# A row scan's transposes on TensorE: as two of 64 rows each, one per row tile with a PSUM bank of its own

## The chip, the cores and the metric

One core of one Trainium2 chip runs the whole program. The metric is the device time of one execution in microseconds. An execution's span runs from its first to its last instruction; the time of the run is a little longer than the span.

## The reference, cut to what matters

The input x is 8 images of 512 x 512 pixels with 32 channels. Two layers follow each other; each adds to x a function of its group-normalised value.

```python
x = x + L0(gn(x))       # L0: rfft2, keep 32x32 modes, mix channels per mode, irfft2
x = x + L1(gn(x))       # L1: scan over the image rows

def step(carry, row):                     # conv_row: 5 taps along W, 32 -> 32 channels
    r = relu(conv_row(row + carry) + b)
    return (r, r)                         # r is carried to the next row, and is that row's output
```

The second layer is sequential: row t of all images needs the result of row t - 1.

## The kernel before

The program has two halves. The first, up to about 1.1 ms, computes the low modes of the first layer and ends in "row spectra", the modes after the inverse transform along H. The second is the row scan: for each of 512 image rows it finishes the first layer (the inverse DFT along W, plus x), normalises, runs one step of the recurrence and adds the result. The change lies in the scan alone.

**Layout.** The 8 images are two groups (g = 0, 1) of 4. In x1, the sum of the first layer, the 128 partitions hold pixel positions and the free dimension holds image and channel. The convolution wants channels on partitions: a pair of images fills 128 partitions as 2 images x 2 neighbouring pixels x 32 channels, with half of the partitions for each image. So each row is transposed on TensorE once on the way in (x1 to gx) and once on the way out (r to the output layout). The transposes of one kind are 128x128, four to a PSUM bank.

**PSUM banks.** ps[0] and ps[1]: inverse DFT, one a group. ps[2] and ps[3]: x1 transposes. ps[4] and ps[5]: convolution, one a group. ps[6] and ps[7]: r transposes, one a group.

**One step t of the scan, in program order on each engine** (inside a hardware loop of 16 steps an iteration, 30 iterations, with 16 steps unrolled ahead of it and 16 behind):
- TensorE: convolve(t) (line 564: 3 groups of taps (m) x 2 groups x 2 halves = 12 matmuls of 64x64 weights and 512 columns; each has two records in the trace), then transpose_r(t - 1) for both groups (line 577, 8 transposes), then the x1 transposes of row t + 5 for one pair of images and four rows (prep_t, transpose_x1, line 540, 8 transposes, even rows to ps[2], odd rows to ps[3]), then column_idft(t + 9) (line 527, 4 matmuls, two records each).
- VectorE: next_u(t) for both groups (line 910: max(conv, -b) + gx, the input of the next convolution), add_r(t - 1) for both groups (line 924: transposed r + x1 into the output rows), add_y(t + 9) (lines 899, 901, 902: inverse DFT + x into x1; group 1 in two instructions, since its odd rows are stored with the images in reverse order).
- ScalarE: relu(t) for both groups (line 678, after next_u of the same group), then normalise(t + 5) (line 687: two banks of transposed x1 into gx, one instruction a bank).
- SyncE, once per chunk of 4 rows: load_spectra (line 318), 8 loads of x (load_rows, line 323), 8 stores of output rows (store_chunk, line 330).

The convolution of a group at t + 1 waits for next_u (u_done) and relu (r_done) of that group at t. convolve writes the two halves of group 1 crosswise (`to = 64 * (half ^ g)`), so that the four matmuls of one tap sit in four different 64x64 quarters of the array. For this reason the images of group 1 change halves from row to row, which the reversed orders in the code undo.

**Semaphores that the text names:** u_done, r_done, conv_done count two a step (one a group); rt_done and out_done too; t_done and gx_done two a step (one a bank). x1_done counts add_y.

Of the kernel before, what the change touches and what calls it, by code (L numbers as in the profile page):

```python
# [23 lines left out]
ACT = mybir.ActivationFunctionType  # L24
AX = mybir.AxisListType

P = 128
# [70 lines left out]
def conv_preact_pair(nc, x, spec_w, conv_w, conv_b, tab, out):  # L98
# [3 lines left out]
    G = 2  # L102
# [27 lines left out]
    with ctx:  # L130
# [41 lines left out]
        x1 = [region(16 * s, 16).rearrange("p (g h q b n) -> p g h q b n", g=G, h=CH, q=2, b=BG) for s in range(4)]  # L172
# [40 lines left out]
        idft_begun, conv_begun = sem("idft_begun"), sem("conv_begun")  # L213
        y_done, x1_done, t_done, gx_done = sem("y_done"), sem("x1_done"), sem("t_done"), sem("gx_done")
# [9 lines left out]
        XT_USE = 16 * HH  # L224

# [16 lines left out]
        def _(sp):  # L242
# [83 lines left out]
            def store_chunk(c, c_slot):  # L326
                sp.wait_ge(out_done, 8 * c + 8)
                sp.wait_ge(norm1_ready, 1)
                for b in range(B):
                    sp.dma_start(out_rows[b, :, bass.ds(CH * c, CH), :], out_rows_sb[c_slot][:, b]  # L330
                                 ).then_inc(stored[c_slot], 16)

# [28 lines left out]
            for s in range(2):  # L361
                sp.wait_ge(stored[s], 128 * (CHUNKS // 2))
# [33 lines left out]
        def _(pe):  # L396
# [135 lines left out]
            def transpose_x1(n, slot, pair, k):  # L532
                wait(pe, gx_done, 2 * (n - 1) + k + 1)
                g, a = divmod(pair, 2)
                if k == 1 and g == 1:
                    a = 1 - a
                for h in range(k, CH, 2):
                    for qh in range(2):
                        at = P * (2 * (h // 2) + qh)
                        last = nc.tensor.transpose(ps[2 + k][:, at:at + P],  # L540
                                                   x1[slot][:, g, h, qh, 2 * a:2 * a + 2, :].rearrange("p b n -> p (b n)"),
                                                   ident)
                last.then_inc(t_done, 1)
# [24 lines left out]

            def transpose_r(t, t_slot, g):
                pe.wait_ge(r_done, 2 * t + g + 1)  # L570
                wait(pe, out_done, 2 * (t - 1) + g + 1)
                order = -1 if g == 1 and t_slot % 2 == 0 else 1
                bank = ps[6 + g][:, :].rearrange("p (a b q n) -> p a b q n", a=2, b=2, q=2)
                for a in range(2):
                    for qh in range(2):
                        at = P * (2 * a + qh)
                        last = nc.tensor.transpose(bank[:, a, ::order, qh, :], r[g][t_slot % 2][:, at:at + P], ident)  # L577
                last.then_inc(rt_done, 1)

            def prep_t(n, s):  # L580
                slot, pair = s // 4, s % 4
                if pair == 0:
                    pe.wait_ge(x1_done, 2 * n + 8)
                for k in range(2):
                    transpose_x1(n, slot % 4, pair, k)
# [8 lines left out]
            def steps(it):  # L594

                known = isinstance(it, int)
                for s in range(STEPS):
                    t = STEPS * it + s
                    slot, q = (s + 9) // 4, (s + 9) % 4
                    convolve(t)  # L600
                    if not (known and t == 0):
                        for g in range(G):
                            transpose_r(t - 1, s + STEPS - 1, g)
                    if not (known and t + 5 >= H):
                        prep_t(t + 5, s + 5)
                    if not (known and t + 9 >= H):
                        column_idft(t + 9, 4 * it + slot, slot, q)
# [11 lines left out]
        def _(act):  # L619
# [51 lines left out]
            def relu(t, t_slot, g):  # L671
# [5 lines left out]
                wait(act, rt_done, 2 * (t - 2) + g + 1)  # L677
                nc.scalar.activation(r[g][t_slot % 2], ps[4 + g][:, :], ACT.Relu, bias=bias[:, 0:1]).then_inc(r_done, 1)  # L678

            def normalise(n, s):  # L680
# [3 lines left out]
                for k in range(2):  # L684
                    x = 1 if k == 1 and pair >= 2 else 0
                    act.wait_ge(t_done, 2 * n + k + 1)
                    nc.scalar.activation(gx[slot % 2][:, pair, k::2], ps[2 + k][:, :].rearrange("p (h n) -> p h n", h=2),  # L687
                                         ACT.Identity, scale=norm[:, 0, x, pair:pair + 1],
                                         bias=norm[:, 1, x, pair:pair + 1]).then_inc(gx_done, 1)
# [22 lines left out]
        def _(dve):  # L712
# [177 lines left out]
            def add_y(n, s, it, g):  # L890
# [5 lines left out]
                dst = x1[slot % 4][:, g, :, q // 2, :, C * (q % 2):C * (q % 2) + C]  # L896
# [18 lines left out]
            def add_r(t, s, it, g):  # L915
                slot, row = s // 4, s % 4
                if row == 0 and g == 0:
                    wait(dve, stored[slot % 2], 128 * (slot // 2) + 256 * it)
                dve.wait_ge(rt_done, 2 * t + g + 1)
                order = -1 if g == 1 and row % 2 == 1 else 1  # L920
                v = x1[slot % 4][:, g, row, :, ::order, :]
                dst = out_rows_sb[slot % 2][:, BG * g:BG * (g + 1), row, :].rearrange("p b (q n) -> p q b n", q=2)
                bank = ps[6 + g][:, :].rearrange("p (b q n) -> p q b n", b=BG, q=2)
# [59 lines left out]
```

## Time and profile before

| | us |
|---|---|
| median of 3 runs (3950.15 to 3959.2) | 3953.46 |
| the profiled execution | 3956.14 |
| its span | 3954.5 |
| TensorE matmul busy | 3669.4 (93%), 29964 records |
| TensorE weight loads busy | 1879.8 (48%) |
| VectorE busy | 2545.4 (64%) |
| ScalarE busy | 1932.7 (49%) |
| granted TensorE clock, mean | 0.961 of full speed |
| DMA | 891.95 MB, mean 226 GB/s |

The profile has a page of sums and a trace that can be asked. In the chain of work that ended last TensorE has 80% of the span: line 564 has 34%, line 577 13%, line 527 13%, line 540 11%. "PE" is the matmul side of TensorE, "PEld" its weight loads, which run beside matmuls; DVE is VectorE, ACT ScalarE, SPq the DMA issues of SyncE. A matmul's recorded duration includes its way through the array, so matmuls that follow each other overlap in the records, and what one costs is the distance from start to start. In a timeline, rows of one kind that follow closely are merged (x8: eight of them), with the start of the first and the length of all. Times in windows and timelines count from the start of the span.

### The profile page before, as it was taken

The page shows a single profiled execution, that of the slowest core. Times are in us where ns is not written, and L with a number is a line of the kernel's source. Part 1 is how long each engine was busy: PE and PEld are TensorE (multiplying, and loading weights), DVE is VectorE, ACT ScalarE, POOL GpSimd, SP SyncE. Part 2 cuts the span into 40 slices and gives each one's busy share as a digit, 9 for nine tenths or more (in the row PEclk, how much of TensorE's full clock was granted, in tenths as well). Part 3 has the DMA queues.
Part 4 walks back from the last instruction along what each step waited for, and adds up shares of the span by engine and source line. Part 5 has one row for each costly group of instructions (what it writes and reads, how often), then busy time and mean ns, then how long its engine had stood idle before and what let it go on. Part 6 is the DMA issues. An engine that isn't in the chain of part 4 may idle for free.

```text
span 3954.5 us, 89342 instructions
## 1 busy us (share of the span) xinstructions
PE 3669.4 (93%) x29964; PEld 1879.8 (48%) x29964; DVE 2545.4 (64%) x4789; ACT 1932.7 (49%) x3588; POOL 56.5 (1%) x96
## 2 busy tenths in 40 slices
PE   6889888837669999999999999999999999999998
PEld 2333333336635555555555555555555555555554
DVE  4555555507247777777777777777777777777775
ACT  4555555444434444444444444444444444444444
POOL 1000000100000000000000000000000000000000
PEclk9999999958879999999999999999999999999999
DMA  9999899946877777777777777777777777777674
GB/s 364 367 367 374 351 368 361 269 66 143 183 203 206 202 204 202 204 201 204 201 205 201 204 201 205 201 205 200 205 200 206 200 206 200 206 199 207 199 204 128
DMA packets 1275410, 891.95 MB, mean 226 GB/s; under 512 B 109872, under 2 KB 1223984, under 8 KB 1242288
## 3 DMA queue, kind: packets, MB, share of 16 engines
q1 hardware_dynamic: 1272192, 887.02, 74.2%
q0 software_dynamic: 3120, 3.76, 0.3%
q8 instruction: 45, 0.74, 0.1%
q14 instruction: 53, 0.43, 0.0%
HBM read 584.43 MB, written 306.18 MB: 225 GB/s over the span
## 4 chain that ended last, share of the span: by engine, by line
PE 80%; DMA 12%; SPq 5%; DVE 2%; issue 1%; ACT 0%; ACTq 0%; DVEq 0%
PE ps L564 34%; PE ps L577 13%; PE ps L527 13%; PE ps L540 11%; DMA arena<-in_x_dram 10%; PE ps L410 7%; SPq L289 1%; SPq L305 1%; SPq L254 1%; SPq L323 1%; PE ps L482 1%; PE ps L499 1%; DMA row_spectra<-arena 1%; DVE arena L758 1%; PE ps L433 0%
## 5 line engine op out<-in xcount | busy, mean ns | idle before, releaser
L564 PE MATMUL ps<-arena,conv_w 64*64 64x512 f32 x12288 | 1417.1, 588 | 1.5 <-issue 1.0
L678 ACT ACTIVATE arena<-ps,bias 128x512 f32<-128x512 f32 x1024 | 688.3, 688 | 1437.6 <-DVE arena L910 1435.3
L910 DVE SCALAR_TENSOR_TENSOR arena<-ps,neg_bias,arena 128x512 f32<-128x512 f32 x1022 | 720.2, 746 | 639.2 <-PE ps L564 639.2
L564 PEld LDWEIGHTS ps<-arena,conv_w 64*64 64x64 f32 x12288 | 481.4, 132 | 839.5 <-issue 834.5
L687 ACT ACTIVATE arena<-ps,norm 128x512 f32<-128x512 f32 x1024 | 738.1, 775 | 52.4 <-PE ps L540 52.3
L924 DVE TENSOR_TENSOR arena<-ps,arena 128x512 f32<-128x512 f32 x1024 | 654.2, 680 | 3.3 <-PE ps L577 3.3
L577 PEld LDWEIGHTS ps<-tables,arena 128*128 128x128 f32 x4096 | 438.4, 141 | 416.6 <-issue 415.9
L527 PE MATMUL ps<-arena,tables 64*64 64x512 f32 x4096 | 562.2, 619 | 37.7 <-DVE arena L902 35.0
L410 PE MATMUL ps<-arena,tables 128*64 128x512 f32 x2048 | 493.1, 634 | 110.8 <-DMA arena<-in_x_dram 110.8
L632 ACT ACTIVATE arena<-arena 128x512 f32<-128x512 f32 x640 | 409.3, 645 | 323.7 <-DMA arena<-in_x_dram 317.3
L577 PE MATMUL ps<-tables,arena 128*128 128x128 f32 x4096 | 559.5, 280 | 0.4 <-DVE arena L924 0.4
L540 PE MATMUL ps<-tables,arena 128*128 128x128 f32 x4096 | 532.9, 273 | 0.0
L899 DVE TENSOR_TENSOR arena<-ps,arena 128x512 f32<-128x512 f32 x512 | 354.3, 692 | 199.3 <-PE ps L527 165.7
L540 PEld LDWEIGHTS ps<-tables,arena 128*128 128x128 f32 x4096 | 464.7, 141 | 6.5 <-issue 4.8
L410 PEld LDWEIGHTS ps<-arena,tables 128*64 128x64 f32 x2048 | 160.1, 146 | 409.7 <-issue 380.0
L753 DVE SCALAR_TENSOR_TENSOR arena<-arena 128x512 f32<-128x512 f32 x384 | 241.4, 692 | 113.5 <-DMA arena<-in_x_dram 113.1
L499 PE MATMUL ps<-tables,arena 128*128 128x256 f32 x512 | 141.7, 441 | 83.9 <-DVE arena L822 37.8
L758 DVE COPY arena<-ps 128x512 f32<-128x512 f32 x128 | 88.5, 691 | 194.3 <-PE ps L410 194.3
L901 DVE TENSOR_TENSOR arena<-ps,arena 128x256 f32<-128x256 f32 x512 | 212.1, 414 | 0.0
L902 DVE TENSOR_TENSOR arena<-ps,arena 128x256 f32<-128x256 f32 x512 | 212.0, 414 | 0.0
L499 PEld LDWEIGHTS ps<-tables,arena 128*128 128x128 f32 x512 | 126.1, 312 | 99.5 <-DVE arena L822 38.4
L527 PEld LDWEIGHTS ps<-arena,tables 64*64 64x64 f32 x4096 | 107.2, 132 | 128.9 <-issue 128.9
(69 smaller groups left out, 899.6 us busy)
## 6 DMA issues: line engine op xcount, KB each, us to landing
arena<-in_x_dram SPq DMA_DIRECT2D x256, 1024.0 KB, 9.1
arena<-in_x_dram SPq DMA_DIRECT2D x1024, 256.0 KB, 4.4
out_dram<-arena SPq DMA_DIRECT2D x1024, 256.0 KB, 3.5
row_spectra<-arena SPq DMA_DIRECT2D x16, 2048.0 KB, 22.2
arena<-row_spectra SPq DMA_DIRECT2D x128, 256.0 KB, 3.5
arena<-in_L_conv_W_dram SPq DMA_DIRECT2D x32, 128.0 KB, 4.5
arena<-modes_out SPq DMA_DIRECT2D x32, 128.0 KB, 4.2
modes_out<-arena SPq DMA_DIRECT2D x8, 256.0 KB, 6.2
```

The lines of the kernel that those rows point to most:

```text
L410: last = nc.tensor.matmul(ps[(2 * i + blk) % 4][64 * half:64 * half + 64, :], dft_h[:, hh, :], tile[i % 2][:, hh, at:at + BANK], start=(hh ...
L499: nc.tensor.matmul(ps[n % 4][:, 0:VH], LV[i % 2][:, :, d], idft_h[:, VH * half:VH * (half + 1)], start=True, stop=True).then_inc(v_done, 1)
L527: ins = nc.tensor.matmul(ps[g][64 * half:64 * half + 64, :], idft_w[rows, at:at + 64], Vc[slot % 4][rows, :], start=True, stop=True)
L540: last = nc.tensor.transpose(ps[2 + k][:, at:at + P], x1[slot][:, g, h, qh, 2 * a:2 * a + 2, :].rearrange("p b n -> p (b n)"), ident)
L564: last = nc.tensor.matmul(ps[4 + g][to:to + 64, :], conv[rows, m, :], moving(g, m)[rows], start=(m == 0), stop=(m == 2))
L577: last = nc.tensor.transpose(bank[:, a, ::order, qh, :], r[g][t_slot % 2][:, at:at + P], ident)
L632: ins = nc.scalar.activation(squares_act[g % 2], flat[:, :, 2 * g:2 * g + 2], ACT.Square, accum_out=sq[:, bass.ds(at, 1)])
L678: nc.scalar.activation(r[g][t_slot % 2], ps[4 + g][:, :], ACT.Relu, bias=bias[:, 0:1]).then_inc(r_done, 1)
L687: nc.scalar.activation(gx[slot % 2][:, pair, k::2], ps[2 + k][:, :].rearrange("p (h n) -> p h n", h=2), ACT.Identity, scale=norm[:, 0, x, ...
L899: nc.vector.tensor_tensor(dst, y, src, ALU.add).then_inc(x1_done, 1)
L910: nc.vector.scalar_tensor_tensor(u[g][:, :, :, 1:P + 1], ps[4 + g][:, :].rearrange("p (a q j) -> p a q j", a=2, q=2), neg_bias[:, 0:1], gx ...
L924: nc.vector.tensor_tensor(dst, bank, v, ALU.add).then_inc(out_done, 1)
```

## The change

The two kinds of transposes in the scan are cut along the rows of the array.

- Each 128x128 transpose is now two: rows 0 to 63 and rows 64 to 127 of the source, each with all 128 columns as weights and a 64x64 piece of the identity as the moving operand. The output of each has 128 partitions and 64 columns. Row half jh of x1 goes to ps[2 + jh]; for r, row half `half` goes to bank ps[6 + (half ^ g)], crosswise for group 1.
- A bank of x1 transposes therefore holds all four rows for half of the pixel positions. normalise reads it with two instructions for pairs of group 0 (one a bank) and with four for pairs of group 1 (rows 0, 2 and rows 1, 3 have their images in different order, so their scale differs). t_done counts one a step.
- The x1 tile has its dimensions in another order, and the images of group 1 stay in the order in which they are held until they are stored: store_chunk writes them with two DMAs each, for even and for odd rows, 12 DMAs a chunk in place of 8.
- add_r works on one bank (every second held image of both groups) in place of one group, and waits for the transposes of both groups.
- Order on TensorE: transpose_r of group 0, x1 transposes, transpose_r of group 1, inverse DFT. Before, both groups of r came first. Group 1 waits for group 0's transposes to be complete (rt_first). The x1 transposes wait for both normalise of the step before at once, and relu waits for both groups' r transposes of two steps before. Three semaphore increments that nobody waits for (t_begun, rt_begun) are added.

```diff
-        x1 = [... .rearrange("p (g h q b n) -> p g h q b n", g=G, h=CH, q=2, b=BG) for s in range(4)]
+        x1 = [... .rearrange("p (h q g b n) -> p h q g b n", h=CH, q=2, g=G, b=BG) for s in range(4)]
...
-                for b in range(B):
+                for b in range(BG):
                     sp.dma_start(out_rows[b, :, bass.ds(CH * c, CH), :], out_rows_sb[c_slot][:, b]
                                  ).then_inc(stored[c_slot], 16)
+                for b in range(BG, B):
+                    for odd in range(2):
+                        held = 3 * BG - 1 - b if odd else b
+                        sp.dma_start(out_rows[b, :, bass.ds(CH * c + odd, CH // 2, 2), :],
+                                     out_rows_sb[c_slot][:, held, odd::2]).then_inc(stored[c_slot], 16)
...
-            def transpose_x1(n, slot, pair, k):
-                wait(pe, gx_done, 2 * (n - 1) + k + 1)
+            def transpose_x1(n, slot, pair):
+                wait(pe, gx_done, 2 * n)
+                pe.sem_inc(t_begun, 1)
                 g, a = divmod(pair, 2)
-                if k == 1 and g == 1:
-                    a = 1 - a
-                for h in range(k, CH, 2):
+                for h in range(CH):
+                    held = 1 - a if g == 1 and h % 2 == 1 else a
                     for qh in range(2):
-                        at = P * (2 * (h // 2) + qh)
-                        last = nc.tensor.transpose(ps[2 + k][:, at:at + P],
-                                                   x1[slot][:, g, h, qh, 2 * a:2 * a + 2, :].rearrange("p b n -> p (b n)"),
-                                                   ident)
+                        at = 64 * (2 * h + qh)
+                        for jh in range(2):
+                            rows = slice(64 * jh, 64 * jh + 64)
+                            v = x1[slot][rows, h, qh, g, 2 * held:2 * held + 2, :].rearrange("p b n -> p (b n)")
+                            last = nc.tensor.transpose(ps[2 + jh][:, at:at + 64], v, ident[rows, rows])
                 last.then_inc(t_done, 1)
...
             def transpose_r(t, t_slot, g):
                 pe.wait_ge(r_done, 2 * t + g + 1)
-                wait(pe, out_done, 2 * (t - 1) + g + 1)
-                order = -1 if g == 1 and t_slot % 2 == 0 else 1
-                bank = ps[6 + g][:, :].rearrange("p (a b q n) -> p a b q n", a=2, b=2, q=2)
+                if g == 0:
+                    wait(pe, out_done, 2 * t)
+                else:
+                    pe.wait_ge(rt_first, t + 1)
+                pe.sem_inc(rt_begun, 1)
                 for a in range(2):
+                    held = 1 - a if g == 1 and t_slot % 2 == 1 else a
                     for qh in range(2):
                         at = P * (2 * a + qh)
-                        last = nc.tensor.transpose(bank[:, a, ::order, qh, :], r[g][t_slot % 2][:, at:at + P], ident)
-                last.then_inc(rt_done, 1)
+                        to = 64 * (2 * (2 * g + held) + qh)
+                        for bank in range(2):
+                            half = bank ^ g
+                            rows = slice(64 * half, 64 * half + 64)
+                            last = nc.tensor.transpose(ps[6 + bank][:, to:to + 64], r[g][t_slot % 2][rows, at:at + P],
+                                                       ident[rows, rows])
+                last.then_inc(rt_first if g == 0 else rt_done, 1)
...
                     convolve(t)
                     if not (known and t == 0):
-                        for g in range(G):
-                            transpose_r(t - 1, s + STEPS - 1, g)
+                        transpose_r(t - 1, s + STEPS - 1, 0)
                     if not (known and t + 5 >= H):
                         prep_t(t + 5, s + 5)
+                    if not (known and t == 0):
+                        transpose_r(t - 1, s + STEPS - 1, 1)
...
-                wait(act, rt_done, 2 * (t - 2) + g + 1)
+                wait(act, rt_done, t - 1)
...
-                for k in range(2):
-                    x = 1 if k == 1 and pair >= 2 else 0
-                    act.wait_ge(t_done, 2 * n + k + 1)
-                    nc.scalar.activation(gx[slot % 2][:, pair, k::2], ...)
+                act.wait_ge(t_done, n + 1)
+                for jh in range(2):
+                    to = gx[slot % 2][:, pair].rearrange("p h (q j) -> p h q j", q=2)[:, :, :, 64 * jh:64 * jh + 64]
+                    bank = ps[2 + jh][:, :].rearrange("p (h q j) -> p h q j", h=CH, q=2)
+                    if pair < 2:
+                        nc.scalar.activation(to.rearrange("p h q j -> p (h q) j"), ...)
+                    else:
+                        for x in range(2):
+                            ins = nc.scalar.activation(to[:, x::2], bank[:, x::2], ACT.Identity, ...)
...
-            def add_r(t, s, it, g):
+            def add_r(t, s, it, k):
...
-                dve.wait_ge(rt_done, 2 * t + g + 1)
-                order = -1 if g == 1 and row % 2 == 1 else 1
-                v = x1[slot % 4][:, g, row, :, ::order, :]
-                dst = out_rows_sb[slot % 2][:, BG * g:BG * (g + 1), row, :].rearrange("p b (q n) -> p q b n", q=2)
-                bank = ps[6 + g][:, :].rearrange("p (b q n) -> p q b n", b=BG, q=2)
+                dve.wait_ge(rt_done, t + 1)
+                v = x1[slot % 4][:, row].rearrange("p q g (a b) n -> p (g a) b q n", b=2)[:, :, k]
+                dst = out_rows_sb[slot % 2][:, k::2, row, :].rearrange("p b (q n) -> p b q n", q=2)
+                bank = ps[6 + k][:, :].rearrange("p (b q n) -> p b q n", b=BG, q=2)
```

## Rows read from the trace of the kernel before

**Rows 1.** Busy time by stretch: PE, PEld, VectorE, ScalarE, GpSimd, granted clock, DMA share, GB/s
```profile
1150.00:3890.00 2740.00, 2740.00 (x23936) 1432.49 (x23932) 1972.67 (x3490) 1338.03 (x1995) 0.00 (x0) 1.00 0.71 202
```

**Rows 2.** Timeline of PE, one step: start us, length us, engine, line, operation, shapes, count
```profile
2401.08 2.76 PE L564 MATMUL ps<-arena,conv_w 64*64 64x512 f32 x24
2403.77 1.09 PE L577 MATMUL ps<-tables,arena 128*128 128x128 f32 x8
2404.70 1.04 PE L540 MATMUL ps<-tables,arena 128*128 128x128 f32 x8
2405.67 1.09 PE L527 MATMUL ps<-arena,tables 64*64 64x512 f32 x8
2406.58 1.04 PE L564 MATMUL ps<-arena,conv_w 64*64 64x512 f32 x8
```

**Rows 3.** Timeline of PEld, same step: loads of convolution and inverse DFT
```profile
2401.09 0.15 PEld L564 LDWEIGHTS ps<-arena,conv_w 64*64 64x64 f32 x4 [0.26 <-issue]
...
2405.67 0.21 PEld L527 LDWEIGHTS ps<-arena,tables 64*64 64x64 f32 x8 [0.17 <-issue]
```

**Rows 4.** First r transposes, two narrow windows; durations by line, ns min/median/max
```profile
2403.83 0.25 PEld L577 LDWEIGHTS ps<-tables,arena 128*128 128x128 f32 x2
...
2403.94 0.25 PEld L577 LDWEIGHTS ps<-tables,arena 128*128 128x128 f32 x2
...
L577 PEld LDWEIGHTS ps<-tables,arena x8: 138/141/143, 2403.8 to 2404.5; 128*128 128x128 f32 x8
L577 PE MATMUL ps<-tables,arena x8: 272/273/327, 2403.8 to 2404.6; 128*128 128x128 f32 x8
```

**Rows 5.** Timeline of VectorE and ScalarE in the same step
```profile
2403.88 1.41 DVE L910 SCALAR_TENSOR_TENSOR arena<-ps,neg_bias,arena 128x512 f32<-128x512 f32 x2 [1.21 <-PE ps L564]
2405.21 1.28 DVE L924 TENSOR_TENSOR arena<-ps,arena 128x512 f32<-128x512 f32 x2
...
2407.75 0.41 DVE L902 TENSOR_TENSOR arena<-ps,arena 128x256 f32<-128x256 f32 x1
...
2404.74 1.35 ACT L678 ACTIVATE arena<-ps,bias 128x512 f32<-128x512 f32 x2 [2.81 <-DVE arena L910]
2405.99 1.44 ACT L687 ACTIVATE arena<-ps,norm 128x512 f32<-128x512 f32 x2
```

**Rows 6.** Timeline of PE where the inverse DFT has ended, last steps of the scan
```profile
3901.37 2.76 PE L564 MATMUL ps<-arena,conv_w 64*64 64x512 f32 x24
...
3905.95 3.24 PE L564 MATMUL ps<-arena,conv_w 64*64 64x512 f32 x24
3909.12 1.09 PE L577 MATMUL ps<-tables,arena 128*128 128x128 f32 x8
...
3911.02 2.81 PE L564 MATMUL ps<-arena,conv_w 64*64 64x512 f32 x24
...
3915.66 3.24 PE L564 MATMUL ps<-arena,conv_w 64*64 64x512 f32 x24
```

**Rows 7.** Timeline of PEld in the convolution that starts at 3905.95
```profile
3905.95 0.19 PEld L564 LDWEIGHTS ps<-arena,conv_w 64*64 64x64 f32 x4 [0.17 <-issue]
3906.37 0.22 PEld L564 LDWEIGHTS ps<-arena,conv_w 64*64 64x64 f32 x6 [0.22 <-issue]
```

**Rows 8.** Timeline of VectorE and ScalarE ahead of that convolution
```profile
3904.17 1.41 DVE L910 SCALAR_TENSOR_TENSOR arena<-ps,neg_bias,arena 128x512 f32<-128x512 f32 x2 [1.22 <-PE ps L564]
...
3904.95 1.35 ACT L678 ACTIVATE arena<-ps,bias 128x512 f32<-128x512 f32 x2 [2.81 <-DVE arena L910]
```

**Rows 9.** Durations by line, ns min/median/max: nearest rows of the first half
```profile
L668 ACT ACTIVATE arena<-ps x192: 597/624/792, 875.6 to 1077.2; 128x256 f32<-128x256 f32 x192
...
L507 PEld LDWEIGHTS ps<-R,tables x2: 183/184/186, 1003.1 to 1003.2; 64*128 64x128 f32 x2
```

**Rows 10.** Timeline of the DMA issues of SyncE over one chunk
```profile
2417.66 5.98 SPq L330 DMA_DIRECT2D out_dram<-arena  x8
...
2430.32 4.69 SPq L323 DMA_DIRECT2D arena<-in_x_dram  x8
```

More of the change, by code:

```diff
@@ L169, in conv_preact_pair @@
         x_in = [region(64 + 16 * s, 16).rearrange("p (b h n) -> p b h n", b=B, h=CH) for s in range(2)]
-        x1 = [region(16 * s, 16).rearrange("p (g h q b n) -> p g h q b n", g=G, h=CH, q=2, b=BG) for s in range(4)]
+        x1 = [region(16 * s, 16).rearrange("p (h q g b n) -> p h q g b n", h=CH, q=2, g=G, b=BG) for s in range(4)]
         out_rows_sb = [region(149 + 16 * s, 16).rearrange("p (b h n) -> p b h n", b=B, h=CH) for s in range(2)]
@@ L213, in conv_preact_pair @@
         idft_begun, conv_begun = sem("idft_begun"), sem("conv_begun")
+        t_begun, rt_begun, rt_first = sem("t_begun"), sem("rt_begun"), sem("rt_first")
         y_done, x1_done, t_done, gx_done = sem("y_done"), sem("x1_done"), sem("t_done"), sem("gx_done")
@@ L224, in conv_preact_pair @@
         XT_USE = 16 * HH
+        STORED = 16 * (BG + 2 * BG)
         def turn_modes(eng, b, written, count, read):
@@ L361, in _ @@
             for s in range(2):
-                sp.wait_ge(stored[s], 128 * (CHUNKS // 2))
+                sp.wait_ge(stored[s], STORED * (CHUNKS // 2))
         @block.gpsimd
@@ L583, in prep_t @@
                     pe.wait_ge(x1_done, 2 * n + 8)
-                for k in range(2):
-                    transpose_x1(n, slot % 4, pair, k)
+                transpose_x1(n, slot % 4, pair)
             pe.wait_ge(v_copied_act, V_ACT * 8)
@@ L683, in normalise @@
                     wait(act, u_done, 2 * n - 8)
-                for k in range(2):
-                    x = 1 if k == 1 and pair >= 2 else 0
-                    act.wait_ge(t_done, 2 * n + k + 1)
-                    nc.scalar.activation(gx[slot % 2][:, pair, k::2], ps[2 + k][:, :].rearrange("p (h n) -> p h n", h=2),
-                                         ACT.Identity, scale=norm[:, 0, x, pair:pair + 1],
-                                         bias=norm[:, 1, x, pair:pair + 1]).then_inc(gx_done, 1)
+                act.wait_ge(t_done, n + 1)
[3 more added lines that the diff above has]
+                    if pair < 2:
+                        nc.scalar.activation(to.rearrange("p h q j -> p (h q) j"), bank.rearrange("p h q j -> p (h q) j"),
+                                             ACT.Identity, scale=norm[:, 0, 0, pair:pair + 1],
+                                             bias=norm[:, 1, 0, pair:pair + 1]).then_inc(gx_done, 1)
+                    else:
+                        for x in range(2):
+                            ins = nc.scalar.activation(to[:, x::2], bank[:, x::2], ACT.Identity,
+                                                       scale=norm[:, 0, x, pair:pair + 1], bias=norm[:, 1, x, pair:pair + 1])
+                        ins.then_inc(gx_done, 1)
             act.wait_ge(norm1_ready, 1)
@@ L895, in add_y @@
                 src = x_in[slot % 2][:, BG * g:BG * (g + 1), :, C * q:C * (q + 1)].rearrange("p b h c -> p h b c")
-                dst = x1[slot % 4][:, g, :, q // 2, :, C * (q % 2):C * (q % 2) + C]
+                dst = x1[slot % 4][:, :, q // 2, g, :, C * (q % 2):C * (q % 2) + C]
                 y = ps[g][:, :].rearrange("p (b h c) -> p h b c", b=BG, h=CH)
@@ L913, in next_u @@
                     ALU.max, ALU.add).then_inc(u_done, 1)
-            def add_r(t, s, it, g):
+            def add_r(t, s, it, k):
                 slot, row = s // 4, s % 4
-                if row == 0 and g == 0:
-                    wait(dve, stored[slot % 2], 128 * (slot // 2) + 256 * it)
-                dve.wait_ge(rt_done, 2 * t + g + 1)
-                order = -1 if g == 1 and row % 2 == 1 else 1
-                v = x1[slot % 4][:, g, row, :, ::order, :]
-                dst = out_rows_sb[slot % 2][:, BG * g:BG * (g + 1), row, :].rearrange("p b (q n) -> p q b n", q=2)
-                bank = ps[6 + g][:, :].rearrange("p (b q n) -> p q b n", b=BG, q=2)
+                if row == 0 and k == 0:
+                    wait(dve, stored[slot % 2], STORED * (slot // 2) + 2 * STORED * it)
+                dve.wait_ge(rt_done, t + 1)
+                v = x1[slot % 4][:, row].rearrange("p q g (a b) n -> p (g a) b q n", b=2)[:, :, k]
+                dst = out_rows_sb[slot % 2][:, k::2, row, :].rearrange("p b (q n) -> p b q n", q=2)
+                bank = ps[6 + k][:, :].rearrange("p (b q n) -> p b q n", b=BG, q=2)
                 nc.vector.tensor_tensor(dst, bank, v, ALU.add).then_inc(out_done, 1)
```

## The prediction

> **What bounds the kernel now.** I read the windows first. Over the row scan, some 2.8 ms of the 3954.5 us, TensorE is busy in every microsecond at a granted clock of 1.00, and VectorE and ScalarE are not [rows 1]. So I took one step of the scan apart on TensorE [rows 2]. The convolution of step t starts at 2401.08, the next at 2406.58: a step is 5.50 us (from 2401.08 to 3901.37 [rows 2, 6] there are 273 steps, 5.4955 us each). The convolution takes 2.69 us to the first r transpose, the 8 r transposes 0.93, the 8 x1 transposes 0.97, and the inverse DFT 0.91 us. The 16 transposes with what they cost at their edges are thus 1.90 us, a third of a step.
>
> What does one transpose cost? Weight loads of two successive transposes start 0.11 us apart (2403.83, 2403.94), and so do the matmuls behind them; the first matmul of the group is recorded 327 ns long, the others 273 [rows 4]. The difference, 0.054 us, is the first weight load, which nothing hides; all later ones run beside the matmul before. So a transpose is 0.109 us of streaming 128 identity columns (0.93 less 0.054, over 8), and 16 are 1.75 us. The other 0.15 us of the 1.90 is that first load and about 0.10 us before the 64x64 matmuls can start. A step is then 3.75 us that the change does not touch, plus 16 transposes.
>
> Next to it runs the recurrence, off the path today [rows 5]. VectorE starts the two next_u at 2403.88, ScalarE the two relus at 2404.74; the second relu ends at 2406.09, and group 1 of the next convolution may begin only then, since relu reads the bank that it overwrites. TensorE gets there at 2406.58, so this chain has 0.49 us to spare. The question of this case is what happens when TensorE's own work shrinks by more than that.
>
> **What the end of the scan shows.** The last nine steps have no inverse DFT (all columns are done), so TensorE's work is 0.86 us less there, almost exactly what I expect of the change. Convolutions start at 3901.37, 3905.95, 3911.02, 3915.66 [rows 6]: steps of 4.58, 5.07 and 4.64 us. The short step is TensorE's work alone. In the long one the weight loads show why: 4 loads at 3905.95 belong to group 0, and the rest come as 6 at 3906.37 [rows 7], when relu 1 is done. Group 0 starts early, group 1 late, the convolution is drawn out (3905.95 to 3909.12, 3.17 in place of 2.69 us), but group 0 also ends early, so next_u and relu begin early and the chain wins back in one step what it lost in the other. As a rule: with W for TensorE's own work and C for the chain from a group 0 start to the next group 1 start, two steps take W + C, a step (W + C)/2. Here W = 4.64, C = 5.07, mean 4.85 us. These steps are unrolled; in the loop the same chain, next_u start to relu end, is 2406.09 - 2403.88 = 2.21 us [rows 5] against 2.13 (3906.30 - 3904.17) here [rows 8], so C in the loop is 5.15.
>
> **The change, part by part.**
> 1. Transposes. Each 128x128 one becomes two, of 64 rows and 128 columns of weights with 64 identity columns. Per pair: streaming is half of 0.109, 0.055 us, if the two row tiles run side by side; each load is still of 128 columns, 0.054 us. Do row tiles run side by side? In the convolution 4 loads of four 64x64 tiles lie within 0.15 us; in the inverse DFT all 8 loads take 0.21 us [rows 3]. Two of those tiles share their columns and differ in rows, and write the same partitions of different banks, as the new pairs do. So I take loads and streams of a pair as parallel, and 0.057 us a pair (0.054 to 0.055 and 2 or 3 ns of start). 16 pairs: 0.91 us; W = 3.75 + 0.91 = 4.66 us. Lower bound 0.053 a pair; upper bounds below, with the rivals. The only row of a 64-row, 128-column load is line 507's, 184 ns against 141 ns for a transpose's [rows 4, 9]; it is not a transpose's load, but it could mean 0.043 us more, 0.10 a pair.
> 2. Step length. In the loop (4.66 + 5.15)/2 = 4.905 us, a gain of 0.590 us over 480 steps: 283 us. The 22 unrolled steps with all their work go to (4.66 + 5.07)/2 = 4.865: 14 us. The last nine gain about 0.4 (with x1 transposes) and 0.2 us: 3 us. Sum 300 us. Nearly half of the 0.84 us that TensorE sheds is lost to the chain.
> 3. New waits on TensorE. r's group 1 waits for group 0's transposes to complete (rt_first), with the inverse DFT queued behind it. Between the two stand the x1 transposes, 8 pairs or 0.46 us; the last of group 0 completes about 0.3 us after it starts (one transpose lasts 273 ns [rows 4]), so this costs nothing; without that cover it would be some 0.2 us a step, 0.1 after halving. The x1 transposes now wait for both normalise of the step before: ScalarE ends them 1.4 us after relu [rows 5], long before. The three added semaphore increments are issued ahead of execution. Zero.
> 4. ScalarE. In half of the steps normalise becomes four instructions of 256 in place of two of 512. Nearest row: 624 ns for a 256 of ScalarE in an earlier stage [rows 9]. That is an upper bound, 4 x 0.62 = 2.5 us against 1.44 [rows 5]; the lower one is 1.44, that halves cost half. It comes behind relu 1: 2405.99 + 2.5 = 2408.5, while the next relu starts about 4.9 us after 2404.74. Hidden, 0; what it costs without cover would be 1 us in each second step.
> 5. VectorE. add_r and add_y change only which slots they walk, in runs of the same length; 0. add_r now waits for both groups' transposes. It starts 1.33 us after next_u today [rows 5]; both groups will be there about 1.1 us after it, 1.5 in a step where group 1 is late. The add_y are done at 2408.16 [rows 5] and the next next_u comes a step after 2403.88, at about 2409.4: 1.2 us of slack, about 0.6 left at the new step. 0.
> 6. SyncE and DMA. 12 stores a chunk in place of 8. The 8 take 5.98 us, the loads 4.69 [rows 10]; with 0.75 for each added one that is 14.3 us of issue (the spectra load with it) in a chunk of 19.6. DMA share rises from 0.71 [rows 1] to 0.80. Rows loaded at 2430.32 are used more than four steps later. 0.
>
> The profiled execution took 3956.14 us, its span 3954.5, the median 3953.46, so 3954.5 - 300 in the span is **3654 us** in the median.
>
> **Rivals.**
> - *Chain in full.* The stagger does not carry over with the inverse DFT in between, and each step takes C: 5.15 us, a gain of 0.35 x 512 = 177 us, 3776. Against it: the end of the scan, where the mean was held. Chance 0.05.
> - *Load and stream of a row tile in turn.* Then a pair is 0.054 + 0.055 = 0.109 us, what a whole transpose takes now: no change, 3951 (W above C, so W rules). The same comes out if a 64-row transpose needs two passes, as the convolution's 12 matmuls need 24 records [rows 2]. Against it: today's loads of all 128 rows do start while the matmul before them runs [rows 4]. Chance 0.06.
>   The Trainium skill ("TensorE: Matmul & The Clock Gate", Part 3, The mechanism) states the rule behind this rival, that a weight load overlaps with a matmul in flight only when their row groups differ; the trace does not agree, the loads at 2403.83 and 2403.94 share all rows with the matmuls in flight, and by the rule today's 16 transposes would take 16 x 0.163 = 2.6 us where they take 1.75.
> - *Two row tiles take turns* at 128-column loads: 2 x 0.057 = 0.114 us a pair, W = 5.57, 0.08 us a step more: **slower**, 3954 + 38 = 3992. It decides from 0.109 us a pair on. For it: no row shows two 128-column loads of different row tiles together, and line 507's load is long. Against it: 64-column loads on shared columns do not take turns [rows 3]. With exposed loads on top it would be 0.2 us a pair and over 4600. Chance 0.09.
> - *In between*, a pair of 0.065 to 0.10 us, from 3690 to 3880. Chance 0.06.
>
> **How the numbers follow.** Main case 0.74, its own range 3600 to 3690: 8 ns a step for each ns of a pair is 4.1 us, so 0.053 gives 3638; C of 5.07 also in the loop takes 20 more, a drain at the edges that is 0.1 shorter 25 more; 0.065 a pair gives 3687. The range adds the chain in full and most of the in-between: 3600 to 3780. Faster by over 0.2% (8 us, about what a measurement of this kernel can tell from no change): 0.74 + 0.05 + 0.06 = 0.85; within 0.2%: 0.06; slower: 0.09.
>
> **What would show it.** In the profile after: from the first r transpose to the first inverse DFT matmul 1.06 us in place of 1.90; 8192 transposes each on two lines; convolution starts that alternate between about 4.66 and 5.15 us, or lie at 4.9 with group 1 late by a quarter of a microsecond; split groups of convolution loads as in [rows 7], now all through the scan; VectorE idle in a step about 0.6 us less a step. I am wrong if the transposes still take 1.9 us (tiles in turn), or if they shrink and steps stay at 5.15 (no stagger), or if TensorE stands between its x1 and r transposes (rt_first) or VectorE has no idle time left.

## The result and the profile after

The changed kernel takes 3822.65 us (median of 4 runs, 3813.58 to 3833.48) against 3951.81 before: a ratio of 0.967, interval 0.964 to 0.971. It is faster by 3.3%, 129 us. The forecast was 3654 us, 300 us less than before, with a range that ended at 3780.

From the page of the profile, four of the scan's groups (line, engine, operation, count | busy us, mean ns | idle before and its releaser), and the instruction queue in the list of DMA queues:

```profile
q8 instruction: 369, 6.05, 0.7%
...
L573 PE MATMUL ps<-arena,conv_w 64*64 64x512 f32 x12288 | 1563.5, 610 | 105.3 <-issue 105.2
...
L712 ACT ACTIVATE arena<-ps,norm 128x256 f32<-128x256 f32 x1024 | 492.4, 568 | 2.8 <-PE ps L551 2.8
L594 PE MATMUL ps<-tables,arena 64*128 64x64 f32 x8192 | 449.6, 229 | 2.6 <-issue 2.0
...
L551 PE MATMUL ps<-tables,arena 64*128 64x64 f32 x8192 | 340.2, 223 | 2.4 <-issue 2.0
```

Lines have moved: 573 is the convolution, 594 the r transposes, 551 the x1 transposes, 534 the inverse DFT, 935 next_u, 948 add_r, 696 relu, 707 and 712 normalise. Each kind of transposes has the 8192 records that were forecast. New is that TensorE is idle for 105 us ahead of the convolution for "issue", that is, for nothing that the profile shows as awaited (before: 1.5 us in all), and that queue q8, which carries instructions, moved 369 packets. The same two lines of the page before:

```profile
q8 instruction: 45, 0.74, 0.1%
...
L564 PE MATMUL ps<-arena,conv_w 64*64 64x512 f32 x12288 | 1417.1, 588 | 1.5 <-issue 1.0
```

One step inside an iteration of the loop and the start of the next, timeline of PE (the view of [rows 2]):

```profile
2404.32 2.88 PE L573 MATMUL ps<-arena,conv_w 64*64 64x512 f32 x24
2407.13 0.46 PE L594 MATMUL ps<-tables,arena 64*128 64x64 f32 x8
2407.43 0.66 PE L551 MATMUL ps<-tables,arena 64*128 64x64 f32 x16
2407.93 0.41 PE L594 MATMUL ps<-tables,arena 64*128 64x64 f32 x8
2408.27 1.09 PE L534 MATMUL ps<-arena,tables 64*64 64x512 f32 x8
2409.18 2.97 PE L573 MATMUL ps<-arena,conv_w 64*64 64x512 f32 x24
```

From the first r transpose to the inverse DFT there are 1.14 us in place of 1.90, and the step takes 4.86 us in place of 5.50. Over the whole scan the distances from convolution to convolution are in most steps 4.74 and 5.07 us in turn, or near them. Their mean inside the iterations is 4.93 us; 4.905 was forecast. Then the same view some steps earlier, where the loop jumps back, with the windows of that stretch (PE, PEld, VectorE, ScalarE, GpSimd busy, granted clock, DMA share, GB/s):

```profile
2387.52 2.76 PE L573 MATMUL ps<-arena,conv_w 64*64 64x512 f32 x24
...
2391.36 1.09 PE L534 MATMUL ps<-arena,tables 64*64 64x512 f32 x8
2396.74 5.60 PE L573 MATMUL ps<-arena,conv_w 64*64 64x512 f32 x24 [4.30 <-issue]
2402.27 0.46 PE L594 MATMUL ps<-tables,arena 64*128 64x64 f32 x8
```

```profile
2391.00:2396.70 5.70, 1.45 (x22) 0.49 (x18) 3.27 (x7) 2.68 (x4) 0.00 (x0) 0.88 0.90 245
2396.70:2402.20 5.50, 5.46 (x24) 2.74 (x24) 0.03 (x1) 0.00 (x0) 0.00 (x0) 0.51 0.44 123
2402.20:2404.30 2.10, 2.10 (x42) 1.43 (x42) 2.10 (x4) 1.27 (x3) 0.00 (x0) 1.00 0.04 8
```

The inverse DFT is over at 2392.45, ScalarE's last instruction before the convolution ends at 2393.87 and VectorE's at 2394.27, so neither is waited for, and TensorE stands still for 4.30 us. The idle stretch then costs a second time: the granted clock is at 0.51, the lower of its two levels (1.2 in place of 2.4 GHz), and the convolution takes 5.53 us (2396.74 to 2402.27) in place of 2.69. The loop of 30 iterations jumps back 29 times. At each of the 29 places there is one step of 7.7 to 9.4 us and behind it one of 5.2 to 7.8, and nowhere else in the loop.

### The profile page after: what moved, and what is told of

Its sections match the earlier page's. It is cut to its first block, busy times and chain, and to the rows that moved or that the text cites. A ratio compares the mean times of both kernels' runs of the same rounds, so it can differ in the third digit from the quotient of the medians.

```text
span 3828.5 us, 107527 instructions
## 1 busy us (share of the span) xinstructions
PE 3432.3 (90%) x38156; PEld 1780.0 (46%) x38156; DVE 2521.6 (66%) x4789; ACT 2053.6 (54%) x4100; POOL 56.4 (1%) x96
## 3 DMA queue, kind: packets, MB, share of 16 engines
q8 instruction: 369, 6.05, 0.7%
## 4 chain that ended last, share of the span: by engine, by line
PE 74%; DMA 12%; SPq 6%; issue 5%; DVE 2%; ACT 1%; DVEq 0%; ACTq 0%
PE ps L573 39%; PE ps L534 13%; DMA arena<-in_x_dram 11%; PE ps L594 8%; PE ps L417 7%; PE ps L551 6%; SPq L291 1%; SPq L307 1%; SPq L256 1%; PE ps L506 1%; SPq L325 1%; SPq L268 1%; PE ps L489 1%; DMA row_spectra<-arena 1%; DVE arena L935 1%
## 5 line engine op out<-in xcount | busy, mean ns | idle before, releaser
L573 PE MATMUL ps<-arena,conv_w 64*64 64x512 f32 x12288 | 1563.5, 610 | 105.3 <-issue 105.2
L573 PEld LDWEIGHTS ps<-arena,conv_w 64*64 64x64 f32 x12288 | 718.6, 135 | 844.3 <-issue 783.2
L594 PEld LDWEIGHTS ps<-tables,arena 64*128 64x128 f32 x8192 | 336.3, 139 | 432.2 <-issue 432.1
L712 ACT ACTIVATE arena<-ps,norm 128x256 f32<-128x256 f32 x1024 | 492.4, 568 | 2.8 <-PE ps L551 2.8
L594 PE MATMUL ps<-tables,arena 64*128 64x64 f32 x8192 | 449.6, 229 | 2.6 <-issue 2.0
L707 ACT ACTIVATE arena<-ps,norm 128x512 f32<-128x512 f32 x512 | 368.5, 774 | 50.8 <-PE ps L551 50.8
L551 PE MATMUL ps<-tables,arena 64*128 64x64 f32 x8192 | 340.2, 223 | 2.4 <-issue 2.0
L551 PEld LDWEIGHTS ps<-tables,arena 64*128 64x128 f32 x8192 | 297.2, 139 | 9.2 <-issue 9.2
L506 PEld LDWEIGHTS ps<-tables,arena 128*128 128x128 f32 x512 | 125.4, 311 | 98.7 <-DVE arena L847 38.0
```

The source lines that it names most:

```text
L551: last = nc.tensor.transpose(ps[2 + jh][:, at:at + 64], v, ident[rows, rows])
L573: last = nc.tensor.matmul(ps[4 + g][to:to + 64, :], conv[rows, m, :], moving(g, m)[rows], start=(m == 0), stop=(m == 2))
L594: last = nc.tensor.transpose(ps[6 + bank][:, to:to + 64], r[g][t_slot % 2][rows, at:at + P], ident[rows, rows])
L707: nc.scalar.activation(to.rearrange("p h q j -> p (h q) j"), bank.rearrange("p h q j -> p (h q) j"), ACT.Identity, scale=norm[:, 0, 0, pai ...
L712: ins = nc.scalar.activation(to[:, x::2], bank[:, x::2], ACT.Identity, scale=norm[:, 0, x, pair:pair + 1], bias=norm[:, 1, x, pair:pair + 1])
```

## The experiments

**Theory A:** TensorE's loop body has grown from 1698 to 2221 recorded instructions an iteration (1024 loads and 1024 matmuls of them, where it was 768 and 768), no longer stays in the engine's instruction memory, and each jump back waits for code. **Theory B:** it is work at the boundary that has to do with the new waits or stores. **Theory C:** the steps are longer all over.

**1. TensorE's scan written out, no jump back.**

```diff
-            steps(0)
-            with pe.Fori(1, H // STEPS - 1) as it:
-                steps(it)
-            steps(H // STEPS - 1)
+            for it in range(H // STEPS):
+                steps(it)
```

> The changed kernel with TensorE's scan written out, all 32 x 16 steps in line and no backward jump on that engine; nothing else is touched. Theory A (the loop body of TensorE, 2221 recorded instructions an iteration where it was 1698, no longer stays in its instruction memory, so every jump back waits for code): the two long steps of each iteration (7.7 to 9.4 and 5.2 to 7.8 us) go, 30 x 5.8 us = 174 us, to about 3650. Theory B (the steps are long through work at the boundary that has to do with the new waits or the four added stores): long steps stay wherever a chunk or an iteration of the other engines begins, 3800 or more. Theory C (the new steps are longer all over): steps of 4.9 us are seen already, so no change, 3823.

Measured: 3663.24 us, ratio to the kernel before 0.929 (0.927 to 0.930). The long steps are gone: TensorE is never idle over 2450 us of the scan, and the clock holds (windows, and a pair of steps on PE):

```profile
1150.00:3600.00 2450.00, 2450.00 (x31820) 1259.64 (x31816) 1944.90 (x3482) 1452.11 (x2486) 0.00 (x0) 1.00 0.79 227
```

```profile
2400.89 3.08 PE L573 MATMUL ps<-arena,conv_w 64*64 64x512 f32 x24
...
2405.95 2.78 PE L573 MATMUL ps<-arena,conv_w 64*64 64x512 f32 x24
...
2410.71 0.61 PE L573 MATMUL ps<-arena,conv_w 64*64 64x512 f32 x2
```

Steps of 5.06 and 4.76 us, a long and a short convolution in turn. Written out, the change is worth 284 us (3946.93 for the kernel before in the same series); writing out alone, in the kernel before, is worth nothing (3948.56 us, the control at the end). C falls; A stands. B is not excluded yet, since the register work at the boundary is gone too.

**2 to 5. The kernel before, with a longer loop body.** Only semaphore increments that nobody reads, n = 32, 16, 4 and 8 a step:

```diff
                         column_idft(t + 9, 4 * it + slot, slot, q)
+                    if not known:
+                        for _ in range(n):
+                            pe.sem_inc(pad, 1)
```

> The kernel before, with 32 increments of a semaphore that nobody reads behind each step's inverse DFT on TensorE, inside the loop only: 1698 + 512 = 2210 instructions an iteration, as many as the changed kernel has. The increments are 51 ns each and stand where TensorE's instruction stream is some 1.5 us ahead of the array. Theory A: two long steps an iteration appear in a kernel whose transposes and waits are those of before, 30 x 5.8 = 174 us more, about 4125. Theory B: no change, 3952. If the increments themselves cost time, every step is longer, not two of sixteen.

> The same with 16 increments a step, 1698 + 256 = 1954 instructions an iteration. The Trainium skill (Runtime: NRT & Kernel Launch, Instruction fetch mechanics) gives TensorE room for 2048 instructions. Theory A with that size: no change, 3952. If the limit is lower, or if it is the increments that cost, it is slower by 100 us and more.

> The kernel before with 4 increments a step in the loop: 1698 + 64 = 1762 recorded instructions an iteration. An increment has a pitch of 151 ns in the kernel with 16 of them; four are 0.6 us, less than the 1.5 us that TensorE's instruction stream is ahead, so the steps themselves stay at 5.50 us. If the body must fit into 7 of the 16 KB blocks (1792 instructions), this one still fits: 3947, no long steps. If the limit is nearer to 1698, two long steps an iteration, about 3947 + 30 x 5.5 = 4110.

> The same with 8 increments a step: 1826 recorded instructions, 1.2 us of increments, still below the 1.5 us. With a limit of 7 blocks two long steps an iteration appear while the other steps stay at 5.50 us, about 4110. If the limit is 1954 or just below, 3947.

| increments a step | recorded instructions an iteration | time, us | ratio (interval) | steps inside an iteration | jumps back with long steps |
|---|---|---|---|---|---|
| 0 (before) | 1698 | | 1 | 5.50 | 0 of 29 |
| 4 | 1762 | 4089.48 | 1.035 (1.033 to 1.037) | 5.50 | 21 of 29 |
| 8 | 1826 | 4175.48 | 1.057 (1.055 to 1.058) | 5.50 | 29 of 29 |
| 16 | 1954 | 4586.92 | 1.163 (1.161 to 1.165) | 6.3 to 6.6 | 29 of 29 |
| 32 | 2210 | 6363.59 | 1.612 (1.609 to 1.614) | 10.1 to 10.7 | 29 of 29 |

The first two of these four missed: with 16 and 32 increments every step is longer. An increment is recorded as 51 ns, but in the trace of the kernel with 16 they follow each other at 151 ns, so 16 take 2.4 us, more than the instruction stream is ahead of the array. So I ran 4 and 8, which are covered, and they are the clean ones: the steps inside an iteration are 5.50 us as before, and only the two at a jump are long. TensorE's matmul side waits ahead of the convolution (us in total, times, longest), with 4 and with 8 increments:

```profile
PE ps L565 <- issue: 83.2, 22, 5.2
...
PE ps L565 <- issue: 141.1, 30, 5.8
```

Both missed in size. With 8 a jump costs (4175.48 - 3953.42) / 29 = 7.7 us, where 5.5 was expected. With 4 a jump that stalls costs 6.5 us, and 8 of the 29 pass with steps of 5.50 us: 1762 instructions lie at the edge of what is held. The kernel with 8, PE:

```profile
2440.37 2.76 PE L565 MATMUL ps<-arena,conv_w 64*64 64x512 f32 x24
2445.86 2.76 PE L565 MATMUL ps<-arena,conv_w 64*64 64x512 f32 x24
2456.24 5.14 PE L565 MATMUL ps<-arena,conv_w 64*64 64x512 f32 x24 [4.70 <-issue]
2464.12 2.76 PE L565 MATMUL ps<-arena,conv_w 64*64 64x512 f32 x24
```

The steps here are 10.38 and 7.88 us, in a kernel with the transposes, waits and stores of before. This excludes B. With 1698 recorded instructions no jump stalls, with 1762 most do and with 1826 all: the kernel before stood right below the limit. The record counts instructions well enough for this: written out, the changed kernel has 65 instruction packets more than the kernel before (293 and 228) for 524 more recorded instructions in each of the 32 stretches of 16 steps, 258 to a packet.

The Trainium skill ("Runtime: NRT & Kernel Launch", Instruction fetch mechanics) says that TensorE's instruction memory holds 128 KiB, 2048 instructions, that it is refilled in blocks of 16 KiB, and that a taken branch to a target outside of a window of two such blocks stalls for a fetch. The block size agrees (6.05 MB in 369 packets are 16.4 KB each), and so does the stall at a jump back. The sizes do not: a body of 1762 stalls though it is below 2048, and the body of 1698 does not stall though it is far longer than two blocks. By 2048 the kernels with 4, 8 and 16 increments would have kept their time at the jump; the measurement decides.

**6. Half as many jumps.** The changed kernel with 32 steps in the loop body.

```diff
-            with pe.Fori(1, H // STEPS - 1) as it:
-                steps(it)
+            with pe.Fori(0, (H // STEPS - 2) // 2) as two:
+                for half in range(2):
+                    steps(2 * two + (half + 1))
```

> The changed kernel with 32 steps in TensorE's loop body and 15 jumps back in place of 30 (some 4400 instructions an iteration). Theory A (each jump back to code that is no longer held waits for it, 5.3 us a jump by 3823 - 3663 over 30): half of the stalls, 3663 + 15 x 5.3 = 3743, with two long steps every 32. If what counts is the amount of code fetched and not the jump, it stays near 3823, since as much code passes. If it is work at a chunk's or an iteration's boundary of the other engines (theory B), two long steps stay every 16.

Measured: 3745.99 us, ratio 0.950 (0.948 to 0.951), 3 us from the expectation. Long steps stand at every 32nd step only, 14 times, though the loops of the other engines still turn every 16 steps; that is against B once more. The 14 jumps cost 83 us over the written-out kernel, 5.9 each; the 29 of the changed kernel cost 159, 5.5 each. (The expectations count 30 and 15 jumps, one too many.) The price is paid per jump and not per byte of code: the instruction packets hardly change, 325 for 369.

**7 and 8. Half of the change:** r transposes, stores and layout as before, only the x1 transposes and normalise as in the changed kernel; once in the loop, once with TensorE written out.

```diff
-                for k in range(2):
-                    transpose_x1(n, slot % 4, pair, k)
+                transpose_x1(n, slot % 4, pair)
```

> The kernel before, its loop kept, with only the x1 transposes split into row tiles and normalise with them: 1698 + 256 = 1954 recorded instructions an iteration, without the increments of the padded kernel. TensorE's own work of a step is 3.75 + 8 x 0.109 + 8 x 0.057 = 5.08 us, the chain 5.15, the mean 5.11, without stalls 3952 - 0.385 x 490 = 3763. If the room is 2048 instructions as recorded, 3763 and no long steps. If the limit lies between 1698 and 1954, as the long steps of the kernel with 16 increments say, 30 stalls of some 5 us come on top: about 3915.

> The same half of the change with TensorE's scan written out. By every theory of the stalls they are gone; what is tested is the step: (5.08 + 5.15) / 2 = 5.11 us, 3763. Linear in the split transposes, without the halving by the chain, it would be half of the way of the full change: (3947 + 3663) / 2 = 3805.

Measured: 3998.79 us in the loop, ratio 1.013 (1.011 to 1.015), 1.3% slower than before, and 3828.87 written out, 0.970 (0.969 to 0.972). The difference, 170 us, is 5.9 us a jump. This loop body is longer by loads and matmuls and not by many increments, and it stalls at all 29 jumps too. Both are some 66 to 84 us above what I expected, for another reason. PE, written out:

```profile
2403.17 1.09 PE L579 MATMUL ps<-tables,arena 128*128 128x128 f32 x8
2404.20 0.71 PE L544 MATMUL ps<-tables,arena 64*128 64x64 f32 x16
2404.84 1.09 PE L528 MATMUL ps<-arena,tables 64*64 64x512 f32 x8
2405.75 0.61 PE L566 MATMUL ps<-arena,conv_w 64*64 64x512 f32 x4
```

The 8 full r transposes now take 1.03 us up to the next kind, where they took 0.93: going from 128-row to 64-row transposes costs an edge of 0.10 us. The 8 pairs of x1 take 0.64 us where they take 0.50 between r transposes of their own kind; that part of this is the first load, which nothing covers (0.05 us by [rows 4]), is an estimate. TensorE's own work comes to 5.26 us, above the chain, so the step is 5.26 and not a mean. The full change has no such edge, as both kinds are of 64 rows.

**9. No early start.** The written-out changed kernel; group 0 of the convolution also waits for group 1's next_u and relu.

```diff
-                pe.wait_ge(u_done, 2 * t + 1)
-                wait(pe, r_done, 2 * t - 1)
+                pe.wait_ge(u_done, 2 * t + 2)
+                wait(pe, r_done, 2 * t)
```

> The written-out changed kernel in which group 0 of the convolution also waits for next_u and relu of group 1, so that no group can start early. Theory of the stagger (a step is the mean of TensorE's own work W and the chain C, 4.74 and 5.07 us in the trace): without it each step takes the chain in full, about 5.1 us, 3663 + 0.2 x 500 = 3763, with no alternation of step lengths. If the alternation were an accident and the mean set by something else, no change, 3663.

Measured: 3752.22 us, ratio 0.951 (0.949 to 0.952). The alternation is gone, each step takes the chain (PE), in three of four steps 5.07 us and in the fourth 5.15 to 5.18:

```profile
2401.20 2.95 PE L573 MATMUL ps<-arena,conv_w 64*64 64x512 f32 x24
...
2406.26 2.95 PE L573 MATMUL ps<-arena,conv_w 64*64 64x512 f32 x24
...
2411.33 3.04 PE L573 MATMUL ps<-arena,conv_w 64*64 64x512 f32 x24
```

These are steps of 5.06 and 5.07 us. The early start of group 0 is worth 89 us of the 284.

**10. Neighbours of the same row tile.** The written-out changed kernel; in each block of transposes first all of one tile, then all of the other.

```diff
-                for h in range(CH):
-                    held = ...
-                    for qh in range(2):
-                        at = 64 * (2 * h + qh)
-                        for jh in range(2):
+                for jh in range(2):
+                    for h in range(CH):
+                        held = ...
+                        for qh in range(2):
+                            at = 64 * (2 * h + qh)
```

(and in transpose_r the loop over the banks outermost)

> The written-out changed kernel with the same 32 transposes a step in another order: in each block all of one row tile, then all of the other, so that neighbours in the queue are of the same tile. If the gain is that neighbouring matmuls of different row tiles run beside each other, it is lost: 0.057 us for each of 32, W = 3.75 + 1.82 = 5.57 us, above the chain, 3663 + 0.66 x 500 = about 3995. If the array takes from its queue whatever tile is free, blocks of 8 and 4 overlap across their order and it stays near 3663.

Measured: 3752.74 us, ratio 0.952 (0.950 to 0.954): neither of the two. PE:

```profile
2403.85 0.47 PE L594 MATMUL ps<-tables,arena 64*128 64x64 f32 x8
2404.15 0.96 PE L551 MATMUL ps<-tables,arena 64*128 64x64 f32 x16
2404.95 0.47 PE L594 MATMUL ps<-tables,arena 64*128 64x64 f32 x8
2405.35 1.09 PE L534 MATMUL ps<-arena,tables 64*64 64x512 f32 x8
```

The first block, 4 and 4, still takes 0.30 us, as when they alternate. Transposes of one tile start 0.062 us apart in this trace, so eight in turn would take 0.50: the second tile's four run beside the first's although they are behind them in the queue. (The records do not name the tile; this is read from the times.) The block of 8 and 8 takes 0.80 in place of 0.50, and the last block of 4 and 4 0.40 in place of 0.34, so there the overlap is only partial. All transposes take 1.50 us in place of 1.14, TensorE's own work reaches 5.10 us, and the step with it. So the two row tiles do run side by side, and neighbours in the queue should alternate.

**11. VectorE and ScalarE written out too** (the same edit as in the first experiment, on their loops).

> The written-out changed kernel with VectorE's and ScalarE's scans written out too. In the unrolled last steps of the kernel before, the chain from next_u to the end of relu was 2.13 us where it was 2.21 in the loop, through register work ahead of waits. If that holds, the chain is 0.08 us shorter and a step 0.04: 3663 - 20 = 3643. If the code of the two engines comes too slowly, long steps appear in them.

Measured: 3654.64 us (3648.03 to 3656.54), ratio 0.927 (0.925 to 0.928). It is the lowest of all, though its interval touches that of the first experiment (0.927 to 0.930). It was expected 20 us below the first experiment, and it is 9. The steps of 5.15 us are gone and the others are as they were, so the register work sat in one step of four and not in each. Both written-out versions beat both kernels.

## Why the prediction was wrong

The step that failed is the sum of part 2, "a gain of 0.590 us over 480 steps", with part 3 behind it, "The three added semaphore increments are issued ahead of execution. Zero". Both take it that the instruction stream keeps ahead of the array in every step. I counted what the array has to do for 32 in place of 16 transposes and not what it means for the stream that an iteration of the loop has 523 more instructions; the jump back has no term in the sum, without a reason given, and no rival named it. The rows had no stall to read; what could be read is that the loop body was long and q8 silent.

The runs show what stood in its place: 3822.65 - 3663.24 = 159 us for 29 jumps back, 5.5 each. In the trace of the changed kernel TensorE is idle for 104 us ahead of the convolutions at these jumps (2.8 to 4.5 us each), and these convolutions take 62 us more than 2.69 us each (3.0 to 5.6): 27 of the 29 have a mean granted clock of 0.50 to 0.67, two have 1.00 and take 2.97 us. Together that is 166 us, and the two profiled executions are 167 us apart (3830.40 and 3663.39). Without the jumps, 3663.24 us are 9 us from the forecast.

By its other steps:
- **Transposes, part 1: right in kind, a little too low.** The row tiles run side by side (experiment 10). A pair costs (1.14 - 0.15) / 16 = 0.062 us, not 0.057. The rule that was weighed there, by which load and stream of a tile would take turns at 0.109 us a pair, did not hold for 64-row tiles either.
- **Step length inside an iteration, part 2: the mean rule is right, its number partly by luck.** W = 4.74 (4.66 forecast), C = 5.07 (5.15 forecast), and the sum is 9.81 both times. The two errors, 0.08 us each, cancel: the pair was too cheap, and the 0.08 us of register work that I gave to every chain appears in one step in four (5.15 to 5.18 us) only, and in none with all engines written out (experiment 11). Experiment 9 shows the halving by the chain: without it 5.06 us each.
- **Waits, part 3 otherwise: right.** TensorE has no gap between x1 and r transposes (2407.43, 2407.93 above).
- **ScalarE, part 4: right.** 568 ns a piece, below the bound of 624; four take 1.9 us, hidden.
- **VectorE, part 5: right, no cost.** add_r does wait for the transposes now and then, 8.1 us in 2000, but VectorE still waits for the convolution ahead of next_u, so those 8 us are not on the path. In the written-out kernel that idle time is 1.0 us a step, where about 0.6 was forecast. Waits of after and of the written-out kernel, 1600 to 3600 us (us in total, times, longest):

```profile
DVE arena L935 <- PE ps L573: 504.3, 379, 7.9
...
DVE arena L948 <- PE ps L594: 8.1, 45, 0.7
```

```profile
DVE arena L933 <- PE ps L573: 390.8, 406, 1.2
```

- **Stores, part 6: right.** The DMA share in the written-out kernel is 0.79 (0.80 forecast). The 12 stores take 7.3 us of issue in one chunk (4 and 8 of them), less than the 9 assumed:

```profile
2424.73 2.33 SPq L332 DMA_DIRECT2D out_dram<-arena  x4
2427.24 4.97 SPq L337 DMA_DIRECT2D out_dram<-arena  x8
```

- **Rivals.** None happened. That tiles take turns would have made TensorE's work 5.57 us; that the chain counts in full, 5.07.

Open is why the limit lies where it does and why 8 of 29 jumps pass with a body of 1762 (by the trace, every fourth one, and the first). Open is also why the idle stretches differ in length from jump to jump.

## What to carry to other kernels

When a change makes more and smaller instructions, count the instructions of the loop body per engine and look at the instruction queue's packets: few packets in a long loop mean that its body is held (45 here), and a change that takes it over the limit pays at each jump, with the clock's fall on top if TensorE idles. Many packets alone are no cost: the kernel before, written out, has 228 and the same time. Compare the distances from step to step over a whole iteration and not one step in its middle, and write the loop out (or lengthen its body) if the jump is what costs. Here the engine's own work W fell below a chain C that runs over the other engines, and one of two groups could start early: the step was (W + C)/2, so half of each further gain in W still counts.

## What the runs showed of the hardware that I had not expected

- TensorE's loop: 1698 recorded instructions an iteration run without a fetch, 1762 stall at 21 of 29 jumps (4089.48 against 3953.42 us), 1826 at all; a body of 32 steps stalls half as often.
- A semaphore increment on TensorE is recorded as 51 ns but comes at a pitch of 151 ns: 32 a step made steps of 10.1 to 10.7 us.
- Straight-line code of TensorE is no burden: the kernel before, written out, has the same time. This was a control:

> Control: the kernel before with TensorE's scan written out as in the unrolled changed kernel. Theory A: its body stays in the instruction memory anyway and its steps are bound by the array, so no change, 3952, and code is streamed without stalls at 5.5 us a step. If writing out has a gain of its own (register work, jump), it is faster by that.

  Measured: 3948.56 us, ratio 1.000 (0.999 to 1.001), with 228 instruction packets in place of 45.
- The array takes matmuls of a free row tile from behind those of a busy one: four of them fully in one block (0.30 us for 4 and 4), eight only in part (0.80 us for 8 and 8; experiment 10).
